# Rows of the last network's parts A and B turned by VectorE and DMA instead of TensorE

### Which function is being tuned?

```python
def _L3_gnn_ref(x, adj, W1, b1, W2, b2, W3, b3, g1, be1, g2, be2, g3, be3):
    dinv = jnp.sum(adj, axis=-1) ** (-0.5)
    A = adj * dinv[:, None] * dinv[None, :]
    h1 = x @ W1 + b1
    n1 = _layernorm(jax.nn.relu(A @ h1) + h1, g1, be1)
    h2 = n1 @ W2 + b2                                   # end of part A
    n2 = _layernorm(jax.nn.relu(A @ h2) + n1, g2, be2)
    h3 = n2 @ W3 + b3                                   # end of part B
    n3 = _layernorm(jax.nn.relu(A @ h3) + n2, g3, be3)
    return n3

# x is (3327, 256) float32, adj is (3327, 3327) float32
h = jnp.maximum(_layernorm(x), 0.0); x = x + _L0_gnn_ref(h, adj, ...)
h = jnp.maximum(_layernorm(x), 0.0); x = x + _L1_gnn_ref(h, adj, ...)
h = jnp.maximum(_layernorm(x), 0.0); x = x + _L2_gnn_ref(h, adj, ...)
h = jnp.maximum(_layernorm(x), 0.0); x = x + _L3_gnn_ref(h, adj, ...)
return x
```

### Which lines change?

For tiles 0 to 22 of 26 in LAYER3A and in LAYER3B, TensorE's two transposes go. VectorE transposes the row within 32x32 blocks (`transposed`), and sixteen transfers from SBUF to SBUF bring the blocks to their partitions (`move`): twelve issued by SyncE, four by ScalarE, each of 32 partitions with two runs of 32 floats. ScalarE and VectorE cut the result from SBUF, and the product with the weights comes one tile later than before. The last three tiles of each stage go on as before (`catching_up` puts the order right), the buffers ZT and HT lie in free space of other buffers, and four instead of two tiles of these stages stand ahead of the loop.

```diff
 COUNT_AT = 8
 PROJECT_AT = 2
 UNFOLDED = 4
+B = 32
 K = 32
 TOP = 700
 NBITS = 31
...
         FKEEP = at("FKEEP", [P, NP], F32, h_at + 12 * NP)
         XL = at("XL", [P, T, F], F32, h_at)
+        def spare(home, pitch, i):
+            return -(-(home + 4 * pitch * (T - 3)) // 32) * 32 + 4 * F * i
+        ZT = {LAYER3A: [at(f"ZTA{s}", [P, F], F32, spare(h_at, HC, s)) for s in range(2)],
+              LAYER3B: [at(f"ZTB{s}", [P, F], F32, spare(base, FP, s)) for s in range(2)]}
+        HT = {LAYER3A: [at(f"HTA{s}", [P, F], F32, spare(h_at, HC, 2 + s)) for s in range(2)],
+              LAYER3B: [at(f"HTB{s}", [P, F], F32, spare(hn_at, FP, s)) for s in range(2)]}
         WARM = at("WARM", [P, 512], BF16, hn_at)
         away = (hn_at - base) // 4
         LOW_HIGH = at("LOW_HIGH", [P, away + T * FP], F32R, base)
...
         proj_done, tanh_done, h2hi_ready, h2lo_ready = (
             sem("proj_done"), sem("tanh_done"), sem("h2hi_ready"), sem("h2lo_ready"))
         node_ready = sem("node_ready")
+        ht_by_sp, ht_by_act = ({p: [sem(f"ht_by_{by}_{p}_{s}") for s in range(2)] for p in (LAYER3A, LAYER3B)}
+                               for by in ("sp", "act"))
         dense_done, dense_kept = sem("dense_done"), sem("dense_kept")
         nst_high = sem("nst_high")
         nbr_hi, nbr_ready = sem("nbr_hi"), sem("nbr_ready")
...
             if p in IN_OTHER:
                 return bass.AP(LOW_HIGH, j * FP, [[away + T * FP, P], [away, 2], [1, F]])
             return bass.AP(H, j * HC, [[T * HC, P], [F + ONE, 2], [1, F]])
+        MOVED = (LAYER3A, LAYER3B)
+        ALL_BUT_LAST = T - 4
+        BY_SP, BY_ACT = (0, 1, 2), (3,)
+        def moves(groups):
+            return 16 * len(groups) * (P // B)
+        def by_dma(p, t):
+            return p in MOVED and (not isinstance(t, int) or t <= ALL_BUT_LAST)
+        def lagging(p, k):
+            return p in MOVED and k.before(T - 2)
+        def catching_up(p, k):
+            return p in MOVED and isinstance(k.t, int) and k.t == T - 2
+        def statically(p):
+            return UNFOLDED if p == LAYER0 or p in MOVED else 2
+        def move(issue, eng, p, k, groups, arrived):
+            eng.wait_ge(rt_done, T * p + k.t + 1)
+            source = ZT[p][k.s][:, :].rearrange("p (a q i) -> p a q i", a=C, i=B)
+            turned = HT[p][k.s][:, :].rearrange("p (a g i) -> p a g i", a=C, i=B)
+            for g in groups:
+                for q in range(P // B):
+                    issue(turned[q * B:(q + 1) * B, :, g, :], source[g * B:(g + 1) * B, :, q, :]).then_inc(
+                        arrived[p][k.s], 16)
         def one_region(p, k):
...
             sp.wait_ge(node_ready, T)
             sp.wait_ge(ein_done, EIN_PRIME + T)
-            for p in (LAYER2, LAYER3A, LAYER3B):
-                load_all(p, adjb)
+            load_all(LAYER2, adjb)
+            for p in MOVED:
+                for t in range(3):
+                    load(p, Tile(t // 2, t % 2), adjb)
+                load(p, Tile(1, 1), adjb)
+                move(sp.dma_start, sp, p, Tile(0, 0), BY_SP, ht_by_sp)
+                with sp.Fori(2, T // 2) as u:
+                    for s in range(2):
+                        load(p, Tile(u, s), adjb)
+                        move(sp.dma_start, sp, p, Tile(u - 2 + s, 1 - s), BY_SP, ht_by_sp)
             def load_x(k):
                 if beyond(k.u):
...
                 if p == LAYER3C:
                     return
                 act.wait_ge(rt_done, n + 1)
+                if by_dma(p, k.t):
+                    act.wait_ge(ht_by_sp[p][k.s], moves(BY_SP) * (k.u + 1))
+                    act.wait_ge(ht_by_act[p][k.s], moves(BY_ACT) * (k.u + 1))
+                    act.wait_ge(dense_done, n)
+                    nc.scalar.activation(HTHI[:, :], HT[p][k.s][:, :], ACT.Copy).then_inc(hthi_ready, 1)
+                    return
                 if p == LAYER0:
                     act.wait_ge(proj_done, k.u + 1)
                     nc.scalar.activation(HTHIP[:, :, k.s, :], pt[:, 0:F].rearrange("p (a i) -> p a i", a=C),
...
                         return
                     if old:
                         cross(p, k.prev())
+                    if lagging(p, k) or catching_up(p, k):
+                        before = k.prev().prev()
+                        if beyond(k.t - 2):
+                            next_high(p, before.prev())
+                        if catching_up(p, k):
+                            turned(p, before)
+                        hi(p, k.next(), 0)
+                        if lagging(p, k) and beyond(k.t - 1):
+                            turned(p, before)
+                        row(p, k.prev())
+                        if catching_up(p, k):
+                            next_high(p, before)
+                            turned(p, k.prev())
+                        hi(p, k.next(), 1)
+                        if lagging(p, k):
+                            move(act.dma_start, act, p, k.prev(), BY_ACT, ht_by_act)
+                        return
                     if p in (LAYER2, LAYER3A, LAYER3B) and beyond(k.t - 1):
                         next_high(p, k.prev().prev())
                     if new:
...
                             dense_1(p, k.prev())
                         elif k.s == 0:
                             dense_1(p, Tile(k.u - 1, 0))
-                tiles(act, step)
+                tiles(act, step, first=statically(p) if p else 2)
             dense_1(LAYER3C, LAST)
             act.wait_ge(out_done, 16 * T)
...
                     dve.wait_ge(xl_in[k.s], 16 * (k.u + 1))
                     nc.vector.tensor_tensor(XL[:, k.t, :], SUM2[:, :], XL[:, k.t, :], ALU.add).then_inc(out_ready, 1)
+            def transposed(p, k):
+                dve.wait_ge(row_ready, T * p + k.t + 1)
+                if beyond(k.t - 1):
+                    dve.wait_ge(htlo_ready, T * p + k.t - 1)
+                    dve.wait_ge(ht_by_sp[p][k.s], moves(BY_SP) * k.u)
+                    dve.wait_ge(ht_by_act[p][k.s], moves(BY_ACT) * k.u)
+                nc.vector.transpose(ZT[p][k.s][:, :], ROW[:, :]).then_inc(rt_done, 1)
             def turned(p, k):
                 if p == LAYER3C:
                     return
                 dve.wait_ge(hthi_ready, T * p + k.t + 1)
+                if by_dma(p, k.t):
+                    nc.vector.tensor_tensor(HTLO[:, :], HT[p][k.s][:, :], HTHI[:, :].bitcast(F32),
+                                            ALU.subtract).then_inc(htlo_ready, 1)
+                    return
                 if p == LAYER0:
                     nc.vector.tensor_tensor(HTLOP[:, :, k.s, :], pt[:, 0:F].rearrange("p (a i) -> p a i", a=C),
                                             HTHIP[:, :, k.s, :].bitcast(F32), ALU.subtract).then_inc(htlo_ready, 1)
...
                         counted(p, k.prev())
                         if p == LAYER0 and k.s == 1 and beyond(k.u):
                             dense(p, Tile(k.u - 1, 0))
+                    if lagging(p, k) or catching_up(p, k):
+                        before = k.prev().prev()
+                        if beyond(k.t - 2):
+                            next_low(p, before.prev())
+                        if catching_up(p, k):
+                            turned(p, before)
+                        lo(p, k, 1)
+                        if catching_up(p, k):
+                            dense(p, before)
+                        scaled(p, k.prev())
+                        if lagging(p, k):
+                            transposed(p, k.prev())
+                            if beyond(k.t - 1):
+                                turned(p, before)
+                        lo(p, k.next(), 0)
+                        if catching_up(p, k):
+                            next_low(p, before)
+                            turned(p, k.prev())
+                            dense(p, k.prev())
+                        elif beyond(k.t - 1):
+                            dense(p, before)
+                        return
                     if p in (LAYER2, LAYER3A, LAYER3B) and beyond(k.t - 1):
                         next_low(p, k.prev().prev())
                     if p == LAYER2 or old:
...
                             dense(p, k.prev())
                     if p == LAYER0 and isinstance(k.t, int) and k.t == 1:
                         first_weights()
-                tiles(dve, step, first=UNFOLDED if p == LAYER0 else 2)
+                tiles(dve, step, first=statically(p))
             dve.wait_ge(xl_in[LAST.s], 16 * (LAST.u + 1))
             nc.vector.tensor_tensor(XL[:, LAST.t, :], SHIFT[:, :], XL[:, LAST.t, :], ALU.add).then_inc(x_shifted, 1)
             nc.vector.tensor_scalar(EPSDEG[:, :], DEG[:, T - 1:T], EPS, None, ALU.mult).then_inc(last_scaled, 1)
...
                         turn(p, k.prev())
                     if k.s == 1 and beyond(k.u):
                         dense_b(p, Tile(k.u - 1, 0))
+                    if catching_up(p, k):
```

(8 more changed lines are left out.)

### Where does the old version spend its time?

The page is one execution under the profiler, slowest core; times in us unless marked ns, Lnnn a source line. Parts: engine busy times, 40 slices in busy tenths (PEclk is TensorE's granted clock), DMA queues, the critical chain, the costliest instruction groups (busy, mean ns, idle before and its releaser), DMA issues.

```text
span 2220.0 us, 41129 instructions
## 1 busy us (share of the span) xinstructions
PE 2210.2 (100%) x12922; PEld 1931.1 (87%) x12922; DVE 1697.9 (76%) x3442; ACT 911.2 (41%) x1171; POOL 300.9 (14%) x358
## 2 busy tenths in 40 slices
PE   9999999999999999999999999999999999999999
PEld 7999998888888888888888888888888888888888
DVE  7988888999886666666677767777777777777777
ACT  6444448999810000000013444444444444443332
POOL 5100002555500000000000000000000000002222
PEclk9999999999999999999999999999999999999999
DMA  4544443555310000000103455555555555556664
GB/s 150 172 154 154 154 154 124 173 173 176 126 42 10 20 10 19 10 19 10 71 9 103 168 189 173 179 186 165 173 168 182 170 169 171 167 182 220 219 214 139
DMA packets 66175, 292.31 MB, mean 132 GB/s; under 512 B 7344, under 2 KB 24112, under 8 KB 66096
## 3 DMA queue, kind: packets, MB, share of 16 engines
q1 hardware_dynamic: 55952, 282.12, 38.7%
q10 hardware_dynamic: 10144, 9.31, 1.3%
HBM read 284.59 MB, written 6.82 MB: 131 GB/s over the span
## 4 chain that ended last, share of the span: by engine, by line
PE 94%; DVE 1%; issue 1%; ACT 1%; POOL 0%; DVEq 0%; POOLq 0%; ACTq 0%
PE bank L1583 35%; PE bank L1548 30%; PE bank L1594 21%; PE bank L1579 3%; PE bank L1580 3%; PE bank L1635 1%; ACT H L743 0%; DVE LO L1045 0%; PE bank L1664 0%; POOL RSTD L611 0%; PE bank L1666 0%; PE bank L1861 0%; PE bank L1817 0%; ACT RAW L639 0%; PE bank L1610 0%
## 5 line engine op out<-in xcount | busy, mean ns | idle before, releaser
L1583 PE MATMUL bank<-H,HI 128*128 128x512 f32 x2002 | 499.0, 399 | 0.0
L1548 PE MATMUL bank<-EHI,H 128*128 128x512 f32 x1560 | 488.3, 394 | 0.0
L1388 DVE SCALAR_TENSOR_TENSOR ACC<-bank,NODE,ACC 128x256 f32<-128x256 f32 x806 | 352.7, 479 | 176.2 <-PE bank L1548 161.7
L1583 PEld LDWEIGHTS bank<-H,HI 128*128 128x128 f32 x2002 | 366.3, 189 | 75.9
L611 POOL TENSOR_TENSOR RSTD<-VE,HALF 128x1 f32 (+1 forms) x130 | 129.8, 999 | 1770.7 <-DVE VE L1108 1764.9
L1594 PE MATMUL bank<-H,LO 128*128 128x256 f32 (+1 forms) x2704 | 358.6, 283 | 0.0
L1548 PEld LDWEIGHTS bank<-EHI,H 128*128 128x128 f32 x1560 | 293.1, 188 | 68.5
L1594 PEld LDWEIGHTS bank<-H,LO 128*128 128x128 f32 x2704 | 341.6, 189 | 9.4 <-DVE LO L1045 0.3
L650 ACT ACTIVATE HI<-RAW 128x1664 fp32r<-128x1664 f32 x156 | 248.3, 1593 | 195.5 <-PE bank L1583 136.2
L1583 PE MATMUL bank<-LOW_HIGH,HI 128*128 128x512 f32 x1326 | 324.8, 394 | 0.0
L1548 PE MATMUL bank<-ELO,H 128*128 128x512 f32 x780 | 306.9, 393 | 0.0
(11 more groups left out here) (200 smaller groups left out, 2672.7 us busy)
## 6 DMA issues: line engine op xcount, KB each, us to landing
RAW<-in_adjb SPq DMA_DIRECT2D x156, 832.0 KB, 4.5
RAWX<-in_adjb SPq DMA_DIRECT2D x52, 832.0 KB, 4.5
RAWY<-in_adjb SPq DMA_DIRECT2D x52, 832.0 KB, 4.7
RAWZ<-in_adjb SPq DMA_DIRECT2D x52, 832.0 KB, 4.5
EW<-in_e_w SPq DMA_DIRECT2D x15, 512.0 KB, 3.5
adj_top<-X ACTq DMA_DIRECT2D x26, 128.0 KB, 4.7
XL<-adj_top SPq DMA_DIRECT2D x26, 128.0 KB, 4.2
out<-XL ACTq DMA_DIRECT2D x26, 128.0 KB, 2.4
```

Source lines behind the costliest of these rows:

```text
L1388: nc.vector.scalar_tensor_tensor(out=ACC[:, t, :], in0=source, scalar=column(NODE[:, t, :], 2 * i + k), in1=ACC[:, t, :], op0=ALU.mult, op ...
L1548: mm = nc.tensor.matmul(psum, lhs(l, a), rhs(r, a), start=a == 0 and i == 0, stop=a == C - 1 and i == 2)
L1583: mm = nc.tensor.matmul(pacc[s][:, :], lhs, both_parts(p, b), start=begin, stop=end and j == HB - 1)
```

### What were the times without the change?

| | |
|---|---|
| time, median of 3 runs | 2221.1 us (2220.49 to 2223.03) |
| the profiled execution, its own time | 2221.84 us |
| its span | 2220.0 us |
| granted clock of TensorE, mean | 0.997 |
| TensorE matmul busy (PE) | 2210.2 us (100%) |
| VectorE busy (DVE) | 1697.9 us (76%) |
| ScalarE busy (ACT) | 911.2 us (41%) |
| GpSimd busy (POOL) | 300.9 us (14%) |
| chain of work that ended last | PE 94%, DVE 1%, ACT 1%, issue 1% |

### What was expected?

The prediction took TensorE to bound the kernel inside parts A and B: 2221.1 us, less 10.1 us for the transposes, plus 1.0 us for waits at the parts' ends, gives 2212.0 us, range 2208.5 to 2218.0 us.

### Faster or slower?

The kernel now needs 1.2% more time.

The changed kernel took 2249.94 us (2248.19 to 2253.24) against 2222.07 us of the kernel before in the same session: a ratio of 1.0125, 95% interval 1.0107 to 1.0142. It is about 28 us slower, where 9 us faster were forecast.

What follows compares the result with a forecast made beforehand.

Steps and rivals of the forecast that it cites:

- What sets the pace before, and what the transposes cost: Parts A and B: TensorE busy 359.87 of 360.00 us; a transpose pair costs 0.22 us, 46 of them save 10.1 us.
- What is added lies beside that path: In each changed tile, VectorE's extra pass (0.4 to 0.5 us), SyncE's issues (4 us) and the transfers would not delay TensorE.
- The transfers would be there in time: In each changed tile, the new transfers take 2.9 us of the DMA engines, with about 7 us before ScalarE reads them.
- The price of an issue: On SyncE, each of twelve issues takes 0.33 us, as for a load, so 4 us of a tile.
- The stalls where the order catches up: At the end of each part, TensorE may wait up to 1 us for the last transfers; 1 us for both together.
- The rival of the prediction, slow runs of 128 bytes: Parts A and B: 100 ns a run instead of 45 delays adjacency loads, about 2298 us; chance of over 0.2% slower 0.12.

### Why was the prediction wrong?

The main cause: ScalarE issues its four transfers ahead of CROSS, its instruction that copies half of a finished tile's result out of PSUM and lets VectorE start its chain. The four issues occupy ScalarE's queue for 2.8 us; CROSS starts 3.3 us after the tile's products are done instead of 0.3 us, and a tile takes 10.49 us, against 10.02 us before the change and 9.79 us with these four issues moved behind CROSS. With that move alone the kernel fell from 2249.9 to 2220.8 us. That is still no faster than the kernel before (2221.5 us beside it), because TensorE stalls at the end of each part; of these ends the prediction took far too little.

- **What sets the pace before, and what the transposes cost.** Right. The prediction let TensorE set the pace and gave the pair of transposes 0.22 us of its list. With the queue of ScalarE out of the way a tile took 9.79 us against 10.02 us, and leaving out one transpose of two in the kernel before gave 3.6 us (1.6 to 5.8).
- **"What is added lies beside that path."** This step failed. The prediction held that nothing added would delay TensorE. It summed SyncE's twelve issues but put ScalarE's four at nothing, without a reason, and did not ask what stands behind them in ScalarE's list. ScalarE is 41% busy over the kernel and 46% in these parts, and that average says nothing about the moment at which CROSS is due. The row of VectorE, ScalarE's cut, the issues, CROSS and the next row became a circle of 10.40 and 10.70 us in turn (CROSS at 1800.36, 1811.06 and 1821.46 us) with no TensorE in it. Two early tiles of part A still ran at 9.8 us (weights product at 1482.72, 1492.53 and 1502.33 us); that the tiles slowed once some slack was used up is a reading and not tested.
- **The transfers would be there in time.** Wrong, but it did not set the pace. The prediction gave them about 7 us before ScalarE reads them. In a steady tile the cut of the turned row started 9.0 us after VectorE's transpose was done, and ScalarE waited 2.8 to 3.0 us for the transfers. With its issues moved behind CROSS it still waited 1.5 us, and the tile took 9.79 us.
- **The price of an issue.** Too small. The estimate took 0.33 us for each of SyncE's issues, as for a load of 832 KB. An issue of 8 KB took 7.64 / 12 = 0.64 us on SyncE and 0.70 us on ScalarE. The Trainium skill (Perfetto Trace Analysis, What "DMA-bound" means) says that such solid slices on an issuing queue are descriptor generation and not data movement; the trace agrees, as moving 96 KB took 7.64 us of SyncE's queue in twelve issues and 1.94 us in three.
- **The stalls where the order catches up.** At the end of a part the product that comes one tile later has to be caught up. Right in kind, far too small: 1 us was allowed for both parts together, and TensorE stood 3.97 us in each, because the last of SyncE's twelve transfers is issued 7 us after the first. The lower clock behind it adds to this: thirteen products at 4.80 instead of 3.2 us. With ScalarE's issues behind CROSS the stalls were 2.98 and 3.00 us. There 46 tiles gave 46 x 0.23 = 10.6 us and the kernel ended 0.7 us below the kernel before, so by this estimate the two ends cost some 10 us. So with ScalarE's issues out of the way, this term alone would have undone the forecast gain. With SyncE's twelve transfers cut to three of the same bytes as well (a kernel that leaves out the moving of these blocks between partitions, so it only prices the issues), the stalls were 1.58 and 1.62 us, the clock stayed up, and the kernel took 2215.3 us.
- **The rival of the prediction, slow runs of 128 bytes.** It did not happen, and the slower time came another way. ScalarE's queue shows 24864 - 10144 = 14720 more packets for (0.017 x 2248.3 - 0.013 x 2220) x 16 = 150 us, about 10 ns each rather than 45 or 100 (the 45 ns were those of packets of 918 bytes on average, 9.31 MB in 10144); from 1755 to 1950 us, in part B, 6080 packets took 2.4% of the 16 engines' time, 12 ns each. The busy time of the DMA engines in a tile rose from 0.53 x 10.0 = 5.3 us to 0.55 x 10.5 = 5.8 us, where 2.9 us more were forecast. The Trainium skill (DMA: Bandwidth & Descriptors, Why small descriptors are slow (HBM only)) says that transfers from SBUF to SBUF don't suffer the penalty of small descriptors. The trace agrees only in part: these 6080 packets moved 0.63 MB, 8.4 KB per us of an engine, where the loads of the kernel before moved 20.4 KB per us in the same stretch (33.60 MB in 52.7%).

The loss adds up roughly. By the starts of CROSS 40 tiles, 20 in each part, ran slow; 40 x (10.49 - 10.02) = 19 us. Each end loses 4 us of stall and, at the lower clock, 1.6 us in thirteen products and about 0.7 us in the six of the weights, so 12.6 us for both. That makes 31 us, against 28 us measured. This sum is an estimate: the extent of the lower clock and the first fast tiles, which work the other way, are not counted exactly.

What was not tried: the moved issues together with an order at the end of a part that waits for the last transfers later, and fewer issues that still bring every block to its partition. So it is open how much of the forecast gain a kernel with the right result can reach: the one measured here, with ScalarE's issues moved, reached none clear of noise.

### What carries over to other kernels?

Before a transfer is added to an engine that also computes, price the issue itself from the trace and read what stands behind it in that engine's list: an engine that is 46% busy can still be the one that releases the next link. When a product is delayed by one step to hide a latency, look at the last steps, where the delay has to be taken back.

### What did the runs show of the hardware?

- The time of an issue did not follow the bytes: 0.64 us for 64 runs of 128 bytes, 1.94 / 3 = 0.65 us for 256 runs of 128 bytes, and 0.33 us for a load of 832 KB.
- Packets of runs of 128 bytes from SBUF to SBUF took 10 to 12 ns of a DMA engine each. The loads of the adjacency matrix did land later beside them: from 1755 to 1950 us their medians from issue to landing were 4.4 us before and 4.6 to 6.1 us after the change. With SyncE's twelve transfers as three of the same bytes they were 4.5 to 4.7 us, so the delay goes with the number of transfers. It cost no time: with ScalarE's issues moved, the medians were 4.6 to 6.2 us and the tile took 9.79 us.
- TensorE's granted clock fell to its lower level with stalls of 3.97, 3.00, 2.98 and 2.41 us in these parts, and stayed up around stalls of 0.92, 1.58 and 1.62 us. At 372.9 us in the kernel before, far from the change, it fell behind one of 1.75 us (0.50 to 0.55).
